# Eight experts' gates spread by TensorE, the broadcasts of the rest held back until the last maxima have landed

### What does this kernel compute?

```python
# x (128, 64, 128) f32, ctx (128, 64, 128); 16 heads of 8; 16 experts, top 4, and one shared expert
def attn(q, k, v, mask):                   # q = layernorm(x), k = v = ctx
    qh, kh, vh = (heads(t @ w.T + b) for t, w, b in ((q, wq, bq), (k, wk, bk), (v, wv, bv)))
    scores = einsum('bhqd,bhkd->bhqk', qh, kh) / sqrt(8) - 10000.0 * (1.0 - mask[:, None, None, :])
    return merge(einsum('bhqk,bhkd->bhqd', softmax(scores), vh))

def swiglu(x, wg, wd, wu):
    return silu(x @ wg.T) * (x @ wu.T) @ wd.T

def ffn(x):
    logits = x @ gate_w.T
    _, sel = top_k(logits + expert_bias, 4)
    rw = softmax(take_along_axis(logits, sel, axis=-1))
    g = zeros((T, 16)).at[arange(T)[:, None], sel].add(rw)
    routed = sum(g[:, e:e + 1] * swiglu(x, w1[e], w2[e], w3[e]) for e in range(16))
    return swiglu(x, sw1, sw2, sw3) + routed

x = x + tanh(g_xattn[0]) * attn(layernorm(x), ctx, ctx, mask)
x = x + tanh(g_ffn[0]) * ffn(layernorm(x))
```

### Which lines change?

`EARLY` goes from 5 to 8: the gates of experts 0 to 7 of the first chunk come by TensorE and ScalarE, and the group of experts 5 to 7 is no longer broadcast by DMA for this chunk. SyncE waits for the DMA of the last quarter's maxima before it stores the gates and issues the two broadcasts that are left (experts 8 to 11 and 12 to 15). The row picker is one column of `pick`, read by the matmul with a step of zero, in place of a copy of it 128 columns wide (`rows_of`, which ScalarE made). A sixth `gated_hid` buffer is added. The list has a new order: before the second chunk's attention, among others, `v` 0, the first chunk's layer norm and its maxima stand earlier, and `k_slow` 1 later.

```diff
-GATED = 5
+GATED = 6
-EARLY = 5
+EARLY = 8
 ORDER = [
...
-    ("router", 0, 6), ("xT", 0), ("ln1_stats", 0), ("ln1_scale", 0), ("rows", 0), ("w_high", 0), ("k_fast", 0),
-    ("w_rest", 0), ("q_fast", 0), ("q_slow", 1), ("small", 0), ("w_high", 1), ("k_slow", 1), ("diag", 0),
+    ("ln1_stats", 0), ("ln1_scale", 0), ("ln1_stats", 1), ("k_fast", 0), ("xT", 0), ("w_high", 0),
+    ("q_fast", 0), ("w_rest", 0), ("v", 0), ("q_slow", 1), ("small", 0), ("w_high", 1), ("diag", 0),
...
-    ("scores", 15), ("max", 15), ("up3", 3), ("st", 8), ("st", 9), ("neg", 3), ("up3", 4), ("down", 0),
-    ("maxT", 3), ("down", 1), ("st", 10), ("st", 11), ("pv", 8), ("pv", 9), ("down", 2), ("st", 12),
-    ("st", 13), ("down", 3), ("st", 14), ("pv", 10), ("pv", 11), ("st", 15), ("norm", 4), ("norm", 5),
-    ("norm", 6), ("up3", 5), ("pv", 12), ("pv", 13), ("up1", 5), ("spread", 4), ("pv", 14), ("pv", 15),
-    ("up1", 6), ("norm", 7), ("up1", 7), ("ln2_stats", 2), ("down", 4), ("ln2_stats", 3), ("up3", 6),
+    ("max", 13), ("up1", 5), ("max", 14), ("scores", 15), ("max", 15), ("neg", 3), ("up3", 4), ("st", 8),
+    ("st", 9), ("maxT", 3), ("down", 0), ("down", 1), ("st", 10), ("st", 11), ("down", 2), ("pv", 8),
+    ("pv", 9), ("norm", 4), ("st", 12), ("st", 13), ("down", 3), ("pv", 10), ("st", 14), ("pv", 11),
+    ("st", 15), ("norm", 5), ("up3", 5), ("spread", 4), ("pv", 12), ("pv", 13), ("up1", 6), ("norm", 6),
+    ("spread", 5), ("spread", 6), ("pv", 14), ("pv", 15), ("up1", 7), ("norm", 7), ("spread", 7), ("down", 4),
...
-        pick, rows_of = sb("pick", [128, EXPERTS]), sb("rows_of", [128, EARLY, 128], F32R)
+        pick = sb("pick", [128, EXPERTS], F32R)
...
                 if step == "gateT":
                     at = cols(CHUNKS[n])
+                    if n == 0:
+                        sp.wait_ge(d_max[CHUNKS[1][1] - 1], 16)
                     sp.wait_ge(g_c, n + 1)
                     sp.dma_start(gate_scr[:, at], gateTr[:, at]).then_inc(d_scr, 16)
...
                 if step == "spread":
                     pe.wait_ge(g_s, 1)
-                    pe.wait_ge(c_rows, 1)
-                    pe.matmul(take(SPREAD_BANKS[n % 2], g_b, n + 1)[:, :], rows_of[:, n, :], gate2T[:, :],
+                    pe.wait_ge(c_pick, 1)
+                    pe.matmul(take(SPREAD_BANKS[n % 2], g_b, n + 1)[:, :], pick[:, n:n + 1].to_broadcast([128, 128]),
+                              gate2T[:, :],
                               start=True, stop=True).then_inc(g_mm, 1)
...
-                if step == "rows":
-                    act.wait_ge(c_pick, 1)
-                    act.activation(rows_of[:, :, :], pick[:, 0:EARLY].unsqueeze(2).to_broadcast([128, EARLY, 128]),
-                                   ACT.Copy).then_inc(c_rows, 1)
...
                 if step == "spread":
                     act.wait_ge(g_mm, n + 1)
+                    if (n + 1) * CH > EXPERTS * CH - STAGED:
+                        act.wait_ge(w_lo, 2 * len(PIECES))
                     act.activation(gate_b[:, n, :], bank[SPREAD_BANKS[n % 2]][:, 0:CH], ACT.Copy).then_inc(g_b, 1)
...
-                    dve.tensor_reduce(pick[:, :], ident[:, 0:2 * EXPERTS].rearrange("k (r e) -> k e r", e=EXPERTS),
-                                      AX_X, ALU.add).then_inc(c_pick, 1)
+                    dve.tensor_tensor(pick[:, :], ident[:, 0:EXPERTS], ident[:, EXPERTS:2 * EXPERTS], ALU.add).then_inc(c_pick, 1)
```

More of the change, by code:

```diff
@@ L63 @@
 ORDER = [
-    ("router", 0, 6), ("xT", 0), ("ln1_stats", 0), ("ln1_scale", 0), ("rows", 0), ("w_high", 0), ("k_fast", 0),
-    ("w_rest", 0), ("q_fast", 0), ("q_slow", 1), ("small", 0), ("w_high", 1), ("k_slow", 1), ("diag", 0),
-    ("scores", 0), ("w_rest", 1), ("q_rest", 1), ("scores", 1), ("max", 0), ("scores", 2), ("w_high", 2),
-    ("k_rest", 1), ("max", 1), ("v", 0), ("ln1_stats", 1), ("scores", 3), ("k_slow", 2), ("max", 2),
-    ("max", 3), ("v", 1), ("neg", 0), ("ln1_scale", 1), ("maxT", 0), ("q_stack", 1), ("v_sum", 0),
@@ L69 @@
[L69 to L72, removed]
[3 rows of a table removed]
-    ("logits", 0), ("diag", 2), ("diag", 3), ("up1", 0), ("router", 0, 0), ("router", 0, 1), ("router", 0, 2),
@@ L77 @@
[L77 to L81, removed]
[7 rows of a table removed]
@@ L89 @@
-    ("router", 1, 3), ("router", 1, 4), ("router", 1, 5), ("up3", 9), ("up3", 10), ("logits", 1), ("up1", 10),
-    ("down", 6), ("down", 7), ("down", 8), ("gexp", 1), ("router", 1, 6), ("router", 1, 7), ("up3", 11),
[8 rows of a table removed]
-    ("down", 27), ("down", 28), ("down", 29), ("up3", 33), ("down", 30), ("down", 31), ("down", 32),
-    ("down", 33), ("out", 0), ("y", 1), ("out", 1),
+    ("ln1_stats", 0), ("ln1_scale", 0), ("ln1_stats", 1), ("k_fast", 0), ("xT", 0), ("w_high", 0),
+    ("q_fast", 0), ("w_rest", 0), ("v", 0), ("q_slow", 1), ("small", 0), ("w_high", 1), ("diag", 0),
@@ new lines @@
+    ("scores", 0), ("q_rest", 1), ("w_rest", 1), ("scores", 1), ("max", 0), ("scores", 2), ("max", 1),
+    ("scores", 3), ("max", 2), ("w_high", 2), ("k_slow", 1), ("max", 3), ("ln1_scale", 1), ("neg", 0),
+    ("maxT", 0), ("w_rest", 2), ("k_rest", 1), ("v_sum", 0), ("v", 1), ("v_sum", 1), ("v_split", 0),
+    ("v_split", 1), ("xT", 1), ("q_stack", 1), ("diag", 1), ("k_stack", 1), ("w_high", 3), ("st", 0),
+    ("q_slow", 2), ("st", 1), ("st", 2), ("scores", 4), ("scores", 5), ("max", 4), ("scores", 6), ("max", 5),
@@ new lines @@
+    ("scores", 7), ("max", 6), ("st", 3), ("max", 7), ("pv", 0), ("pv", 1), ("neg", 1), ("pv", 2), ("norm", 0),
+    ("maxT", 1), ("k_slow", 2), ("pv", 3), ("norm", 1), ("st", 4), ("st", 5), ("k_rest", 2), ("q_rest", 2),
[3 rows of a table added]
+    ("logits", 0), ("diag", 2), ("up1", 0), ("router", 0, 0), ("router", 0, 1), ("router", 0, 2),
+    ("router", 0, 3), ("v_split", 2), ("router", 0, 4), ("router", 0, 5), ("up3", 0), ("scores", 8),
+    ("scores", 9), ("max", 8), ("max", 9), ("gexp", 0), ("up1", 1), ("up1", 2), ("router", 0, 7),
@@ new lines @@
+    ("scores", 10), ("scores", 11), ("max", 10), ("max", 11), ("router", 0, 6), ("up3", 1), ("diag", 3),
+    ("neg", 2), ("gateT", 0), ("up3", 2), ("max", 12), ("up3", 3), ("spread", 0), ("spread", 1), ("up1", 3),
+    ("spread", 2), ("scores", 12), ("maxT", 2), ("up1", 4), ("scores", 13), ("scores", 14), ("spread", 3),
+    ("max", 13), ("up1", 5), ("max", 14), ("scores", 15), ("max", 15), ("neg", 3), ("up3", 4), ("st", 8),
[3 rows of a table added]
+    ("spread", 5), ("spread", 6), ("pv", 14), ("pv", 15), ("up1", 7), ("norm", 7), ("spread", 7), ("down", 4),
@@ new lines @@
+    ("ln2_stats", 2), ("down", 5), ("ln2_stats", 3), ("up3", 6), ("up3", 7), ("ln2_scale", 2),
+    ("ln2_scale", 3), ("x2_rest", 2), ("x2_rest", 3), ("up3", 8), ("x2T", 2), ("up1", 8), ("up1", 9),
+    ("x2T", 3), ("router", 1, 0), ("router", 1, 1), ("router", 1, 2), ("router", 1, 3), ("router", 1, 4),
+    ("up3", 9), ("up3", 10), ("logits", 1), ("up1", 10), ("down", 6), ("down", 7), ("down", 8), ("up1", 11),
+    ("up1", 12), ("router", 1, 5), ("gexp", 1), ("router", 1, 6), ("router", 1, 7), ("up3", 11), ("up3", 12),
[3 rows of a table added]
@@ L101 @@
+    ("up3", 21), ("down", 14), ("down", 15), ("down", 16), ("y", 0), ("down", 17), ("down", 18), ("down", 19),
[4 rows of a table added]
+    ("up3", 33), ("down", 29), ("down", 30), ("down", 31), ("down", 32), ("down", 33), ("y", 1), ("out", 1),
 ]
@@ L236, in build @@
         d_gate = sems("d_gate", len(GATE_GROUPS))
-        c_tanh, c_mask, c_id16, c_pick, c_rows, c_gate, c_bv = (
-            sem(f"c_{n}") for n in ("tanh", "mask", "id16", "pick", "rows", "gate", "bv"))
+        c_tanh, c_mask, c_id16, c_pick, c_gate, c_bv = (
+            sem(f"c_{n}") for n in ("tanh", "mask", "id16", "pick", "gate", "bv"))
         z_rows, g_s, g_mm, g_b = sem("z_rows"), sem("r_g_s"), sem("r_g_mm"), sem("r_g_b")
```

### What did one profiled run look like?

How to read it: one execution, slowest core, us unless ns; L and a number is a source line. 1 busy time by engine, 2 the same in 40 slices (tenths; PEclk the granted TensorE clock), 3 DMA queues, 4 the chain that set the end, 5 groups by cost and what they waited for, 6 DMA issues and landing times. The chain is left out here.

```text
span 177.9 us, 2436 instructions; the slowest of 8 cores (173.1 to 177.9 us)
## 1 busy us (share of the span) xinstructions
PE 131.5 (74%) x760; PEld 84.0 (47%) x760; DVE 82.3 (46%) x260; ACT 71.6 (40%) x133; POOL 90.1 (51%) x91
## 2 busy tenths in 40 slices
PE   5169058777616989970005999999999999989992
PEld 1046054363404766530002577756775765755551
DVE  0337899465565987620000267597433141333313
ACT  3038521747817486950004755422622240321401
POOL 8704602737967055991001768435935266537800
PEclk9957957685555599998555589999999999999999
DMA  4974715201781000199995000000056545530004
GB/s 94 287 203 73 236 60 101 70 4 44 142 241 69 0 0 11 42 75 100 137 176 130 4 0 0 0 4 0 7 113 120 153 127 123 173 140 0 0 0 118
DMA packets 11005, 15.01 MB, mean 84 GB/s; under 512 B 1098, under 2 KB 6218, under 8 KB 10866
## 3 DMA queue, kind: packets, MB, share of 16 engines
q1 hardware_dynamic: 10442, 14.05, 36.2%
q10 hardware_dynamic: 552, 0.82, 1.5%
HBM read 13.42 MB, written 1.38 MB: 83 GB/s over the span
## 5 line engine op out<-in xcount | busy, mean ns | idle before, releaser
L984 POOL TENSOR_TENSOR gated_hid<-hid,gate_b 128x512 f32<-128x512 f32 x32 | 40.5, 1281 | 29.1 <-DVE hid L906 10.3
L684 ACT ACTIVATE silu<-bank 128x512 f32<-128x512 f32 x34 | 20.3, 598 | 43.6 <-DVE hid L906 22.3
L906 DVE TENSOR_TENSOR hid<-silu,bank 128x512 f32<-128x512 f32 x32 | 21.7, 686 | 31.8 <-PE bank L447 16.7
L445 PE MATMUL bank<-x_h,w_h 128*128 128x512 f32 x68 | 33.1, 486 | 1.2 <-DVE hid L906 1.0
L431 PE MATMUL bank<-gated_hid,w_s 128*128 128x512 f32 x68 | 33.0, 611 | 0.0
L967 POOL TENSOR_TENSOR probs_l<-probs,probs_h 128x512 f16<-128x512 f32 x16 | 18.1, 1150 | 20.5 <-ACT probs_h L651 20.4
L447 PE MATMUL bank<-x_l,w_h 128*128 128x512 f32 x68 | 28.0, 412 | 0.0
L446 PE MATMUL bank<-x_h,w_l 128*128 128x512 f32 x68 | 28.0, 412 | 0.0
L522 PE MATMUL bank<-q_diag,k_stack 100*64 100x256 f16 x64 | 8.3, 376 | 19.0 <-DMA q_diag<-maxT_s 18.1
L649 ACT ACTIVATE probs<-bank 128x512 f32<-128x512 f32 x16 | 9.7, 604 | 22.3 <-PE bank L522 22.3
L431 PEld LDWEIGHTS bank<-gated_hid,w_s 128*128 128x128 f32 x68 | 12.8, 193 | 10.3 <-issue 8.5
(11 more groups left out here) (120 smaller groups left out, 192.1 us busy)
## 6 DMA issues: line engine op xcount, KB each, us to landing
gate_b<-gate_scr SPq DMA_DIRECT2D x4, 1024.0 KB, 24.2
gate_b<-gate_scr SPq DMA_DIRECT2D x3, 768.0 KB, 13.2
w_s<-in_w2T SPq DMA_DIRECT2D x1, 1088.0 KB, 8.3
gate_b<-in_w1T SPq DMA_DIRECT2D x2, 320.0 KB, 7.2
gate_b<-in_w3T SPq DMA_DIRECT2D x2, 320.0 KB, 7.4
x_s<-in_x SPq DMA_DIRECT2D x2, 256.0 KB, 6.7
gate_b<-gate_scr SPq DMA_DIRECT2D x1, 512.0 KB, 6.8
out_dram<-x_s SPq DMA_DIRECT2D x4, 128.0 KB, 2.0
```

The costliest lines, as they stand in the source:

```text
L445: pe.matmul(dst[:, :], hi[:, w, :], x2_h[:, at], start=True, stop=False)
L684: act.activation(silu[n % 2][:, :], bank[h_bank(n, 0)][:, :], ACT.Silu).then_inc(f_silu, 1)
L906: dve.tensor_tensor(dst[:, :], silu[n % 2][:, :], bank[h_bank(n, 1)][:, :], ALU.mult).then_inc(f_hid, 1)
L984: pool.tensor_tensor(gated_hid[n % GATED][:, :], hid[n % 2][:, :], gate_b[:, e, :], ALU.mult).then_inc(f_gated, 1)
```

### How long did it take before?

| what | value |
|---|---|
| time, median of 2 | 178.32 us |
| the profiled execution | 179.66 us, span 177.9 us on the slowest core (173.1 to 177.9) |
| TensorE matmul busy | 131.5 us (74%) |
| VectorE busy | 82.3 us (46%) |
| ScalarE busy | 71.6 us (40%) |
| GpSimd busy | 90.1 us (51%) |
| granted TensorE clock, mean by core | 0.815 to 0.859 |
| DMA | 15.01 MB, mean 84 GB/s |

### What happened to the run time?

Faster: a run takes 7.7% less time than it did.

The change takes 164.26 us (median of 11 runs, 163.64 to 165.83) where the kernel before takes 178.44 us in the same comparison (median of 10). The ratio is 0.923, with a 95% interval of 0.919 to 0.926: 14 us less. On some runs the cores of one die run at a lower clock and take some per cent longer, before and after alike; the ratios, and the times given for the experiments, leave those runs out.

A forecast was written before the change was run, and what follows sets the result against it. One small DMA of maxima, behind the gate broadcasts, was taken to set the time: 178.3 less 16.2 wait and 2.5 half clock, plus 2.0 added, gives 161.6; with tenths from the new start, 161.3 us, range 157.5 to 165.5.

The forecast's parts named there:

- one small transfer: Between 79 and 95 us: `st` matmuls of the last quarter wait 16.2 us for the maxima's DMA, behind 2.8 MB of broadcasts.
- The sum for that stage: Stage of the last quarter's wait: 178.3 - 16.2 - 2.5 + 2.0 = 161.6 us.
- 16.2 us of wait: Last quarter's `st` matmuls: the wait for the maxima's DMA into `q_diag`, counted as removed, 16.2 us.
- 2.5 us of half clock: Behind the wait: TensorE ran 8.8 us at clock 0.50; 2.5 of the possible 4.4 us counted as gained.
- 2.0 us of added work and landing: Three more spread matmuls and ScalarE copies, about 1.5 us, plus some 0.5 us for the maxima's DMA to land.
- The new order of the start: Start of the kernel: the new order gains a few tenths, with a spread of some 2 us either way.
- The broadcasts land in time: First chunk's gates: 2 MB start near 79 us, land by about 87 and 95 us; expert 8 is gated about 100 us.
- The picker, the copy left out and the sixth buffer: Smaller parts of the change: they weigh a few tenths at most.

### Why was the prediction right?

The time of 164.3 us lies in the range of 157.5 to 165.5 us and 3 us above the 161.3 forecast; the gain was 14.2 us where 17.0 were expected.

- That one small transfer set the time: right, and the main cause of the outcome. The DMA of the last quarter's maxima (66 packets, 16 KB) stood behind 2.8 MB of gate broadcasts. Its packets moved between 88 and 95 us though it was issued at 76.1 us, and TensorE waited 16.2 us for it; in the changed kernel, where SyncE holds the broadcasts back, they move within 1.7 us of the issue and TensorE's weight load waits 0.2 us. With SyncE's wait taken out of the changed kernel it took 175.3 us again; with this wait as the only change to the kernel before it took 168.9 us against 178.1.
- The sum for that stage (16.2 us of wait, 2.5 us of half clock, 2.0 us of added work and landing; 16.7 us gained): about right. From the first `up1` to the second chunk's first `x2T` the median core takes 17.1 us less, the slowest 18.8; the terms were not measured one by one. On the slowest core the clock stays at 1.00 from 68 us on, where before it was 0.50 for 8.8 us behind the wait.
- The new order of the start, counted as a few tenths gained: this is the step that failed. The new list makes the first `up1` come 2.7 us later on the median core (60.8 against 58.1), 4.4 us between the slowest cores. TensorE needs 3.0 us in the last piece of that stretch before and after, but it lasts 7.1 us instead of 4.4: the second quarter's normalised rows come late, and TensorE waits 3.0 us for them. With the old list put back in the changed kernel the first `up1` was at 58.0 us and the kernel took 163.4 us, so the net loss of the new list is some 0.9 us of the 3 missing, with intervals that overlap; it wins 2.8 us later and loses 1.2 us in the last stage.
- Even a whole removal of that delay returns little: with the old list up to the first `up1` alone, that point came 3.9 us earlier and the kernel took 163.6 us, 0.6 us less. The trace shows VectorE full behind it (7.94 of 8 us between 65 and 73 us on the slowest core) and TensorE waiting; after that slack its granted clock falls to 0.50 once more, for 3.4 us on that core, and on seven of the eight.
- The remaining 2 us: with the old list the stage of the wait became 15.8 us shorter on the median core and not 16.7, and the next 0.5 us longer. That is 1.4 us of it, and short pauses of TensorE (0.8 to 1.3 us on four cores, which the trace puts down to no cause) are in it; the rest is not resolved by a run, with single cores 4 us apart.
- The broadcasts land in time: right for the changed kernel. They are issued at 85.2 us and done near 99 us; on no core does GpSimd wait for them in the first chunk. The prediction had them start near 79 us; the last maxima, issued 5.2 us later than before, and the copy of the gates to `gate_scr`, which now waits too, made it 85.
- The picker, the copy left out and the sixth buffer weigh tenths: right as far as tried. With five buffers the kernel took 165.0 us against 164.3, inside the intervals. Eight experts by TensorE in place of five are worth nothing measurable in the new list (163.2 to 165.2 us with five).
- What was not foreseen: with the wait alone the kernel before gained 9 us only. TensorE then paused 2.7 to 3.9 us on five of the eight cores, close to a block of instructions that moved in the midst of the broadcasts, and on three of them ran at half clock behind the pause. That the block is the cause is inferred from the order in time.

### What carries over to other kernels?

When all engines stand still while the DMA engines are full, look for the small transfer that the next step needs and for what was issued just ahead of it; holding the big one back until the small one has landed cost nothing in this kernel, as the big one had slack (11 us gained, and no wait for it later in the first chunk; with the old list and 2.8 MB, pauses near a fetched block of instructions took some of it back). Look at every small transfer that falls in the time of the big one, not only at the last: without the wait the changed kernel stalled on the maxima of the quarter before. And a stage that starts 3.9 us earlier was worth 0.6 us here, with another engine full in the next stage.

### What did the runs show of the hardware?

- A transfer of 66 small packets on one queue, issued 4 us behind 2.8 MB on another, moved its first packet after 12 us and its last after 19 us; with nothing ahead of it, it took under 2 us.
- With a 16 KB block on the instruction queue, moved 12 to 15 us behind the issue of 2.8 MB of broadcasts, went a pause of TensorE, 2.7 to 3.9 us on five of eight cores, which the profile shows as "issue"; with 2 MB it was 0.8 to 1.3 us on four of eight. In the changed kernel such a block moves at 85 us, with the issue of the broadcasts, and again at 98 us, as they end, on the slowest core, and TensorE does not pause.
- TensorE's granted clock fell to 0.50 behind both pauses of 3.9 us, as it did in and behind the one of 16.2 us; of two pauses of 3.0 us one was followed by it and one was not.
